# Key copies out of PSUM shared between ScalarE and VectorE in a linear attention

## Chip, cores and metric

The kernel runs on one core of one Trainium2 chip. The time is the device time of one launch in microseconds (us).

## What is computed

The whole kernel is four gated blocks on `x` (32 x 64 rows of 512, 2048 rows in all) with a context of the same shape; each block is a cross attention and a feed-forward part, added to `x` through tanh gates. The change lies in the last attention, which works on the layer-normalized rows as `q` and on the context as `k` and `v`, both as 32 batches of 64 channels by 512:

```python
qh = jnp.einsum('bcn,oc->bon', q, Wq).reshape(b, HEADS, DIM_HEAD, -1)
kh = jnp.einsum('bcn,oc->bon', k, Wk).reshape(b, HEADS, DIM_HEAD, -1)
vh = jnp.einsum('bcn,oc->bon', v, Wv).reshape(b, HEADS, DIM_HEAD, -1)
qh = jax.nn.softmax(qh, axis=-2) * SCALE          # over the 64 channels of a head
kh = jax.nn.softmax(kh, axis=-1)                  # over the 512 positions
context = jnp.einsum('bhdn,bhen->bhde', kh, vh)
out = jnp.einsum('bhde,bhdn->bhen', context, qh)
out = out.reshape(b, HIDDEN, -1)
out = jnp.einsum('bcn,oc->bon', out, Wo) + bo[None, :, None]
norm = jnp.maximum(jnp.sqrt(jnp.sum(out * out, axis=1, keepdims=True)), 1e-12)
return out / norm * g * np.sqrt(DIM)
```

## The kernel before

The kernel is written with one queue of instructions for each engine and semaphores between them. Its phases run one after another; the last attention (`attention3_phase`) is the last but one, ahead of the gated feed-forward phase.

The attention has 16 tiles of 128 rows (two batches each, told apart as r = 0 and r = 1). A tile passes through these steps. Each "quarter" below is one of four parts, with index m or n.

- `keys(t, m)`: TensorE makes a quarter of the keys (L2628, six matmuls into `k_ps`); VectorE takes the maxima (L2867, 128x1024); ScalarE takes the exponentials and their sums (L2778, two of 128x512), which sets `k_done`.
- `turn_keys(t, n)`: TensorE transposes a quarter of the exponentials (L2661, four transposes for each r) into a PSUM bank for each r; `keys_out(t, n)` copies each bank to `kt` (L2795); `context(t, n)` multiplies `kt` with the turned context (L2683) into `ctx_acc`.
- `queries(t, n)`: TensorE makes a quarter of the queries (L2639); VectorE takes the maxima for each head (L2873) and subtracts them (L2877, 128x1024); ScalarE takes the exponential (L2783, 128x1024, `queries` in its program); VectorE sums (L2883) and inverts (L2888), which is `sums`; GpSimd multiplies (L2581, `query_probs`).
- `turn_queries(t, m)` (L2650), `queries_out(t, m)` on ScalarE (L2789), `output(t, m)` (L2671): the same for the queries.
- `mixers` (L2696, then `m_t` by VectorE in two scalings at L2901), `squares` (L2706, `ssm` at L2911), `repeat` (L2715, `scaled` at L2918): smaller steps, once a tile. Also once a tile: `moments` (L2851 to L2856) and `normalized` (L2862) of the rows on VectorE, the power of the variance (`rstd`), the split of rows into two bf16 parts and the addition to `x` on GpSimd.

The transposes, `mixers`, `squares` and `repeat` all write into a ring of two PSUM banks. Their order is written out in the list `order`: the i-th user takes bank i modulo 2, and `wait_bank` makes TensorE wait until the user two places before has been read out. `count` says, for each user, which value the reader's semaphore has by then: `act_out` where ScalarE reads the bank, `dve_out` where VectorE does; `by_act` says which.

Every engine has a loop over the index T from 0 to 18, and in one index it works on new keys of tile T (A), turns the keys and makes the queries of tile T-1 (Bq), turns the queries of tile T-2 (C), and finishes tile T-3 (E). The order inside an index is written out by hand for every engine. TensorE's, for a full index, is: turn_keys 0, keys 0, turn_keys 1, queries 0, context 0, squares, context 1, mixers, turn_keys 2, keys 1, turn_queries 0, queries 1, context 2, output 0, turn_keys 3, keys 2, turn_queries 1, queries 2, context 3, repeat, output 1, turn_queries 2, keys 3, turn_queries 3, queries 3, output 2 and 3. ScalarE's is: queries 3, keys_out 0 and 1, output, keys 0, queries 0, keys_out 2, queries_out 0, keys 1, queries 1, keys_out 3, queries_out 1, keys 2, queries 2, queries_out 2, context_out, queries_out 3, keys 3. VectorE's stands in the diff's last part.

Of the kernel before, what the change touches and what calls it, by code (L numbers as in the profile page):

```python
# [16 lines left out]
ACT = mybir.ActivationFunctionType  # L17
# [2456 lines left out]
def attention3_phase(nc, env, d, start):  # L2474

    with ExitStack() as ctx:
# [52 lines left out]
                if 0 <= tile[name] < NT:  # L2529
                    order += [(name, tile[name], m, r) for r in range(2 if name in ("key", "query") else 1)]  # L2530
        at = {key: i for i, key in enumerate(order)}
        by_act = [key[0] in ("key", "query") for key in order]
        count = {key: sum(1 for j in range(i + 1) if by_act[j] == by_act[i]) for key, i in at.items()}

        def bank(key):
            return ring[at[key] % 2]
# [83 lines left out]
        def _(pe):  # L2620
# [55 lines left out]
            def context(t, n):  # L2676
                if n == 0:
                    pe.wait_ge(ct_in[t % 2], 16 * (t // 2 + 1))
                    if t:
                        pe.wait_ge(g_out, t)  # L2680
                pe.wait_ge(act_out, count["key", t, n, 1])
                for r in range(2):
                    last = nc.tensor.matmul(ctx_acc[HALF[r], :], ct[:, t % 2, n, HALF[r]], kt[:, n % 2, r, :],  # L2683
                                            start=(n == 0), stop=(n == NC - 1))
                if n == NC - 1:
                    last.then_inc(g_full, 1)
# [84 lines left out]
        @block.scalar  # L2771
        def _(act):
            def keys(t, m):
                if m == 0 and t >= 2:
                    act.wait_ge(ring_full, at["key", t - 2, 3, 1] + 1)
                act.wait_ge(kmax_ready, M3 * t + m + 1)
                for r in range(2):
                    nc.scalar.activation(kexp[:, t % 2, r, m, :], k_ps[:, r, :], ACT.Exp, bias=nmax[:, t % 2, r, m:m + 1],  # L2778
                                         accum_out=ksum[:, t % 2, r, m:m + 1]).then_inc(k_done, 1)

            def queries(t, n):
                act.wait_ge(q_moved, NC * t + n + 1)
                nc.scalar.activation(qe[:, t % 2, :, n, :], qe[:, t % 2, :, n, :], ACT.Exp).then_inc(qe_done, 1)  # L2783

            def queries_out(t, m):
                for r in range(2):
                    key = ("query", t, m, r)
                    act.wait_ge(ring_full, at[key] + 1)
                    nc.scalar.activation(qt[:, m % 2, r, :], bank(key)[:], ACT.Copy).then_inc(act_out, 1)  # L2789

            def keys_out(t, n):
                for r in range(2):
                    key = ("key", t, n, r)
                    act.wait_ge(ring_full, at[key] + 1)
                    nc.scalar.activation(kt[:, n % 2, r, :], bank(key)[:], ACT.Copy).then_inc(act_out, 1)  # L2795

            def output(t):
                act.wait_ge(o_full, t + 1)
                if t >= 2:
                    act.wait_ge(dve_out, count["repeat", t - 2, 0, 0])  # L2800
                if t:
                    act.wait_ge(ring_full, at["squares", t - 1, 0, 0] + 1)
                nc.scalar.activation(u[:, t % 2, :], acc[:], ACT.Identity, bias=cols[:, 0:1])
                nc.scalar.activation(sq[:], acc[:], ACT.Square, bias=cols[:, 0:1]).then_inc(u_out, 1)

            def context_out(t):
                act.wait_ge(g_full, t + 1)
                if t:
                    act.wait_ge(ring_full, at["mixers", t - 1, 0, 0] + 1)
                nc.scalar.activation(g[:], ctx_acc[:], ACT.Copy).then_inc(g_out, 1)  # L2810

            for T in range(NT + 3):
                A, Bq, C, E = T < NT, 1 <= T <= NT, 2 <= T < NT + 2, T >= 3
                if C:
                    queries(T - 2, 3)
                if Bq:
                    keys_out(T - 1, 0)
                    keys_out(T - 1, 1)
                if E:
                    output(T - 3)  # L2820
                if A:
                    keys(T, 0)
                if Bq:
                    queries(T - 1, 0)
                    keys_out(T - 1, 2)
                if C:
                    queries_out(T - 2, 0)
                if A:
                    keys(T, 1)
                if Bq:  # L2830
                    queries(T - 1, 1)
                    keys_out(T - 1, 3)
                if C:
                    queries_out(T - 2, 1)
                if A:
                    keys(T, 2)
                if Bq:
                    queries(T - 1, 2)
                if C:
                    queries_out(T - 2, 2)  # L2840
                if Bq:
                    context_out(T - 1)
                if C:
                    queries_out(T - 2, 3)
                if A:
                    keys(T, 3)

        @block.vector
        def _(dve):
# [15 lines left out]
            def keys(t, m):  # L2865
                dve.wait_ge(k_full, M3 * t + m + 1)
                nc.vector.tensor_reduce(nmax[:, t % 2, :, m], k_ps[:], AX.X, ALU.max, negate=True)\  # L2867
                    .then_inc(kmax_ready, 1)

            def queries(t, n):  # L2870
                dve.wait_ge(q_full, NC * t + n + 1)
                by_head = q_ps[:].rearrange("p r (h d) -> p r h d", h=H3)
                nc.vector.tensor_reduce(qmax[:, :, n, :], by_head, AX.X, ALU.max).then_inc(q_link, 1)  # L2873
                dve.wait_ge(q_link, NC * t + n + 1)
                if n == 0 and t >= 2:
                    dve.wait_ge(ring_full, at["query", t - 2, 3, 1] + 1)
                nc.vector.tensor_tensor(qe[:, t % 2, :, n, :].rearrange("p r (h d) -> p r h d", h=H3), by_head,  # L2877
                                        qmax[:, :, n, :].unsqueeze(3).broadcast_to([P, 2, H3, HD3]), ALU.subtract)\
                    .then_inc(q_moved, 1)

            def sums(t, n):
                dve.wait_ge(qe_done, NC * t + n + 1)
                nc.vector.tensor_reduce(qsum[:, n], qe[:, t % 2, :, n, :].rearrange("p r (h d) -> p r h d", h=H3),  # L2883
                                        AX.X, ALU.add).then_inc(sum_link, 1)
                dve.wait_ge(sum_link, NC * t + n + 1)
                if t:
                    dve.wait_ge(qp_ready, NC * (t - 1) + n + 1)
                nc.vector.reciprocal(rqsum[:, n], qsum[:, n]).then_inc(qr_ready, 1)  # L2888
# [5 lines left out]
            def mixers(t):  # L2894
                key = ("mixers", t, 0, 0)
                dve.wait_ge(rk_done, t + 1)
                dve.wait_ge(ring_full, at[key] + 1)
                if t:
                    dve.wait_ge(o_full, t)
                for r, src in enumerate((acc, bank(key))):  # L2900
                    last = nc.vector.scalar_tensor_tensor(  # L2901
                        m_t[:, r], src[:, 0:M3 * HD3].rearrange("p (m o) -> p m o", m=M3), float(HD3) ** -0.5,
                        rksum[:, t % 2, r].unsqueeze(2).broadcast_to([P, M3, HD3]), ALU.mult, ALU.mult)
                    last.then_inc(m_ready if r == 0 else dve_out, 1)
# [16 lines left out]
            for T in range(NT + 3):  # L2921
                A, Bq, C, E = T < NT, 1 <= T <= NT, 2 <= T < NT + 2, T >= 3
                if A:
                    keys(T, 0)
                if C:
                    sums(T - 2, 3)
                if Bq:
                    queries(T - 1, 0)
                    key_sums(T - 1)
                if E:  # L2930
                    squares(T - 3)
                if C:
                    mixers(T - 2)
                if A:
                    moments(T)
                    keys(T, 1)
                if Bq:
                    sums(T - 1, 0)
                    queries(T - 1, 1)
                if A:  # L2940
                    normalized(T)
                    keys(T, 2)
                if Bq:
                    sums(T - 1, 1)
                    queries(T - 1, 2)
                if E:
                    scaled(T - 3)
                if A:
                    keys(T, 3)
                if Bq:  # L2950
                    sums(T - 1, 2)
                    queries(T - 1, 3)
# [544 lines left out]
```

## Time and profile before

| | |
|---|---|
| median of 3 runs | 2623.2 us (2621.74 to 2623.68) |
| the profiled execution | 2622.39 us |
| its span | 2620.6 us, granted clock 0.96 |
| TensorE matmul busy | 2305.3 us, 88% |
| VectorE busy | 1859.2 us, 71% |
| ScalarE busy | 1300.1 us, 50% |
| GpSimd busy | 1093.6 us, 42% |

All traces are of one execution; times in them count from the start of its span. PE is TensorE, PEld its weight loads, DVE VectorE, ACT ScalarE, POOL GpSimd. The time of the execution is 1.8 us longer than the span. Matmul ends are modelled. An operation's recorded duration reaches a little into the start of the next on the same engine.

### The profile page before, as it was taken

How to read it: one execution, taken by the hardware profiler on the slowest of the kernel's cores; microseconds unless marked ns; L12 is line 12 of the kernel's file. 1: busy time of each engine (PE TensorE's matmuls, PEld its weight loads, DVE VectorE, ACT ScalarE, POOL GpSimd, SP SyncE). 2: the span in 40 equal slices, each digit the busy share in tenths (PEclk: the TensorE clock that was granted, in tenths of full speed). 3: DMA queues.
4: the chain of work that ended last, by engine and by line, in shares of the span. 5: the costliest groups of instructions: out<-in, count | busy, mean ns of one | idle time of the engine just before them, and what ended most of it. 6: DMA issues, size and time to landing. Idle time of an engine off the chain costs nothing. (4 is left out here: it accounts for less than half of the span.)

```text
span 2620.6 us, 42900 instructions
## 1 busy us (share of the span) xinstructions
PE 2305.3 (88%) x16316; PEld 1260.3 (48%) x16496; DVE 1859.2 (71%) x3032; ACT 1300.1 (50%) x2526; POOL 1093.6 (42%) x900
## 2 busy tenths in 40 slices
PE   2899999999999999778878896758988987899998
PEld 1555555555555555445535453324444444334444
DVE  6576767777676776557757986638888884887765
ACT  3344444444444444344524344646767764556665
POOL 2233333323233321213334442545565554466665
PEclk9999999999999999888979998879999998899999
DMA  4110101010101000110010000010000000210000
GB/s 169 41 41 2 41 2 42 1 41 2 41 2 41 1 33 1 36 48 25 9 63 5 9 1 31 1 39 25 17 20 22 17 13 2 85 61 17 17 17 17
DMA packets 25714, 72.01 MB, mean 27 GB/s; under 512 B 3170, under 2 KB 12002, under 8 KB 23324
## 3 DMA queue, kind: packets, MB, share of 16 engines
q1 hardware_dynamic: 25500, 69.14, 7.4%
q8 instruction: 137, 2.24, 0.4%
q14 instruction: 77, 0.63, 0.1%
HBM read 63.89 MB, written 4.19 MB: 26 GB/s over the span
## 5 line engine op out<-in xcount | busy, mean ns | idle before, releaser
L524 PE MATMUL a_ring<-a_w,a_ot 128*128 128x512 bf16 x1504 | 337.2, 381 | 2.0 <-issue 0.3
L450 PE MATMUL a_ring<-x_high,a_w 128*128 128x512 bf16 x961 | 296.9, 380 | 1.6
L3136 PE MATMUL f_ring<-f_xt,f_wgu 128*128 128x512 bf16 x877 | 229.6, 381 | 3.1 <-DVE f_part L3299 0.6
L3299 DVE SCALAR_TENSOR_TENSOR f_part<-f_ring,f_s_cols,f_part 128x512 f32<-128x512 f32 x224 | 167.9, 749 | 89.5 <-ACT f_part L3209 86.5
L524 PEld LDWEIGHTS a_ring<-a_w,a_ot 128*128 128x128 bf16 x1536 | 146.0, 98 | 175.0 <-issue 9.7
L392 POOL TENSOR_TENSOR a_q_r<-a_q_se,a_minus_half 128x16 f32<-128x16 f32 x32 | 92.8, 2900 | 328.6 <-DVE a_q_se L706 328.6
L3209 ACT ACTIVATE f_part<-f_ring,f_s_cols 128x512 f32<-128x512 f32 x224 | 153.2, 685 | 117.7 <-PE f_ring L3136 117.6
L3073 POOL TENSOR_TENSOR f_part<-f_part 128x512 f32<-128x512 f32 x112 | 159.4, 1424 | 117.8 <-DVE f_part L3299 117.8
L450 PE MATMUL a_ring<-x_low,a_w 128*128 128x512 bf16 x512 | 194.6, 380 | 1.8 <-issue 0.2
L434 PE MATMUL a_ring<-a_w,ctx_high 128*128 128x256 bf16 x1024 | 172.4, 275 | 25.0 <-DVE a_w L743 21.8
L581 ACT ACTIVATE a_sc<-a_sc 128x1024 f32<-128x1024 f32 x32 | 33.8, 1057 | 314.5 <-DVE a_sc L651 314.5
L3149 PE MATMUL f_out<-f_wd,f_h 128*128 128x512 bf16 x657 | 178.3, 379 | 4.4 <-POOL f_h L3078 3.2
L383 POOL TENSOR_TENSOR a_sc<-a_sc,a_rden 128x1024 f32<-128x1024 f32 x32 | 60.8, 1901 | 275.1 <-DVE a_rden L658 275.1
L2581 POOL TENSOR_TENSOR a_qe<-a_qe,a_rqsum 128x1024 f32<-128x1024 f32 x64 | 121.7, 1901 | 126.6 <-DVE a_rqsum L2888 126.6
L450 PEld LDWEIGHTS a_ring<-x_high,a_w 128*128 128x128 bf16 x1024 | 100.3, 98 | 120.6 <-issue 7.6
L669 DVE TENSOR_TENSOR a_q<-a_ring,a_q 128x512 bf16<-128x512 f32 x128 | 88.3, 690 | 85.9 <-ACT a_q L575 85.5
L434 PE MATMUL a_ring<-a_w,ctx_low 128*128 128x256 bf16 x512 | 140.8, 275 | 0.0
L574 ACT ACTIVATE a_q_sq<-a_ring 128x512 f32<-128x512 f32 x128 | 76.4, 597 | 124.9 <-PE a_ring L450 124.9
L3136 PEld LDWEIGHTS f_ring<-f_xt,f_wgu 128*128 128x128 bf16 x896 | 85.6, 98 | 108.4 <-issue 4.7
L2867 DVE TENSOR_REDUCE a_nmax<-a_k 128x2 f32<-128x1024 f32 x64 | 78.3, 1223 | 71.1 <-PE a_k L2628 71.0
L434 PEld LDWEIGHTS a_ring<-a_w,ctx_high 128*128 128x128 bf16 x1024 | 98.5, 99 | 51.7 <-issue 22.6
L2783 ACT ACTIVATE a_qe<-a_qe 128x1024 f32<-128x1024 f32 x64 | 67.7, 1057 | 95.5 <-DVE a_qe L2877 95.5
(378 smaller groups left out, 5490.5 us busy)
## 6 DMA issues: line engine op xcount, KB each, us to landing
staged<-in_w SPq DMA_DIRECT2D x8, 2560.0 KB, 23.1
staged<-in_f_w SPq DMA_DIRECT2D x14, 768.0 KB, 4.0
x_res<-in_x SPq DMA_DIRECT2D x4, 1024.0 KB, 10.1
ctx_f<-in_ctxT SPq DMA_DIRECT2D x4, 1024.0 KB, 14.7
e_c_f<-in_ctx SPq DMA_DIRECT2D x8, 512.0 KB, 3.4
last_rows_f<-in_ctx SPq DMA_DIRECT2D x16, 256.0 KB, 2.9
last_ct<-in_ctxT SPq DMA_DIRECT2D x16, 256.0 KB, 2.7
out_x<-x_res SPq DMA_DIRECT2D x16, 256.0 KB, 2.0
```

The costliest lines, as they stand in the source:

```text
L392: nc.gpsimd.tensor_tensor(q_r[:], q_se[:], minus_half[:], ALU.pow).then_inc(rq_ready, 1)
L434: last = nc.tensor.matmul(out[:, j * KVCOLS:(j + 1) * KVCOLS], env.ct[a][:, c, t * P:(t + 1) * P], wg[b][:, WKV0 + c * KVCOLS:WKV0 + (c + ...
L450: last = nc.tensor.matmul(out[:], wg[a][:, cols:cols + HD0], env.xt[b][:, c, (k % NS) * W:(k % NS + 1) * W], start=(c == 0 and i == 0), st ...
L524: last = nc.tensor.matmul(out[:], ot[a][:, h, t * P:(t + 1) * P], wg[b][:, WO0 + h * D:WO0 + (h + 1) * D], start=(h == 0 and i == 0), stop ...
L669: nc.vector.tensor_tensor(q[1][:, :, h, :], bank(n, k, QI + h)[:].rearrange("p (b s) -> p b s", s=S), q[0][:, :, h, :], ALU.subtract)\
L2581: nc.gpsimd.tensor_tensor(e, e, rqsum[:, n].unsqueeze(3).broadcast_to([P, 2, H3, HD3]), ALU.mult)\
L2867: nc.vector.tensor_reduce(nmax[:, t % 2, :, m], k_ps[:], AX.X, ALU.max, negate=True)\
L3073: nc.gpsimd.tensor_tensor(part[:, s % 2, i, 0, :], part[:, s % 2, i, 0, :], part[:, s % 2, i, 1, :], ALU.add).then_inc(summed, 1)
L3136: last = nc.tensor.matmul(bank(key)[:], wgu[:, c, i, k * P:(k + 1) * P], xt[p][:, n % 2, k, :], start=(p == 0), stop=(p == 1))
L3149: last = nc.tensor.matmul(out_ps[t][:], h[a][:, s % 3, t * P:(t + 1) * P], wd[b][:, c, :], start=(c == 0 and p == 0), stop=(c == C3 - 1 an ...
L3209: nc.scalar.activation(part[:, s % 2, i, k // 2, :], bank(key)[:], ACT.Copy, scale=s_cols[:, c, i, k:k + 1]).then_inc(act_out, 1)
L3299: nc.vector.scalar_tensor_tensor(acc, bank(key)[:], s_cols[:, s % C3, i, k:k + 1], acc, ALU.mult, ALU.add).then_inc(dve_out, 1)
```

## The change

`keys_out` is split between two engines. For every quarter, ScalarE copies the bank of r = 0 as before; the bank of r = 1 is copied by VectorE, with a `tensor_copy`. `by_act` now names the queries and the keys of r = 0 alone, so TensorE waits on `dve_out` for the banks with keys of r = 1, and `context` waits on both semaphores. In VectorE's order the four copies of an index stand behind keys 0, ahead of queries 0, behind mixers and ahead of queries 1.

```diff
-        by_act = [key[0] in ("key", "query") for key in order]
+        by_act = [key[0] == "query" or key[0] == "key" and key[3] == 0 for key in order]
...
-                pe.wait_ge(act_out, count["key", t, n, 1])
+                pe.wait_ge(act_out, count["key", t, n, 0])
+                pe.wait_ge(dve_out, count["key", t, n, 1])
...
             def keys_out(t, n):
-                for r in range(2):
-                    key = ("key", t, n, r)
-                    act.wait_ge(ring_full, at[key] + 1)
-                    nc.scalar.activation(kt[:, n % 2, r, :], bank(key)[:], ACT.Copy).then_inc(act_out, 1)
+                key = ("key", t, n, 0)
+                act.wait_ge(ring_full, at[key] + 1)
+                nc.scalar.activation(kt[:, n % 2, 0, :], bank(key)[:], ACT.Copy).then_inc(act_out, 1)
...
+            def keys_out(t, n):
+                key = ("key", t, n, 1)
+                dve.wait_ge(ring_full, at[key] + 1)
+                nc.vector.tensor_copy(kt[:, n % 2, 1, :], bank(key)[:]).then_inc(dve_out, 1)
...
                 if A:
                     keys(T, 0)
+                if Bq:
+                    keys_out(T - 1, 0)
                 if C:
                     sums(T - 2, 3)
                 if Bq:
+                    keys_out(T - 1, 1)
                     queries(T - 1, 0)
                     key_sums(T - 1)
                 if E:
                     squares(T - 3)
                 if C:
                     mixers(T - 2)
+                if Bq:
+                    keys_out(T - 1, 2)
                 if A:
                     moments(T)
                     keys(T, 1)
                 if Bq:
                     sums(T - 1, 0)
+                    keys_out(T - 1, 3)
                     queries(T - 1, 1)
                 if A:
                     normalized(T)
```

## Rows read from the trace of the kernel before

**Rows 1.** Windows, steady part: us, busy time (x count) by engine, PEclk, DMA share, GB/s

```profile
1790.00:2167.00 377.00, 338.50 (x2570) 170.76 (x2568) 313.11 (x402) 266.44 (x526) 218.36 (x161) 1.00 0.06 18
```

**Rows 2.** Timeline of VectorE, two indices: start, us, line, operation [idle before <-releaser]

```profile
1951.65 0.42 DVE L2901 SCALAR_TENSOR_TENSOR a_m_t<-a_acc,a_rksum 128x256 f32<-128x256 f32 x1 [1.23 <-issue]
...
1979.74 0.42 DVE L2901 SCALAR_TENSOR_TENSOR a_m_t<-a_acc,a_rksum 128x256 f32<-128x256 f32 x1 [1.23 <-issue]
```

**Rows 3.** Waits of TensorE, 1790 to 2167: us in total, times, longest us

```profile
PE a_ring L2650 <- ACT a_kt L2795: 17.2, 14, 1.2
PE a_ring L2661 <- ACT a_kt L2795: 15.3, 13, 1.2
```

**Rows 4.** Timeline around turn_keys 3 and turn_queries 1 of one index

```profile
1956.47 1.16 DVE L2873 TENSOR_REDUCE a_qmax<-a_q 128x16 f32<-128x1024 f32 x1
...
1957.45 1.09 PE L2661 MATMUL a_ring<-ident,a_kexp 128*128 128x128 f32 x8
1957.67 1.23 DVE L2877 TENSOR_TENSOR a_qe<-a_q,a_qmax 128x1024 f32<-128x1024 f32 x1
...
1958.47 0.82 PE L2628 MATMUL a_k<-last_rows,last_w 64*128 64x512 bf16 x6
...
1958.93 1.06 ACT L2783 ACTIVATE a_qe<-a_qe 128x1024 f32<-128x1024 f32 x1 [2.01 <-DVE a_qe L2877]
...
1959.89 1.06 ACT L2795 ACTIVATE a_kt<-a_ring 128x512 f32<-128x512 f32 x2
...
1960.52 1.14 PE L2650 MATMUL a_ring<-ident,a_qe 128*128 128x128 f32 x8 [1.23 <-ACT a_kt L2795]
```

**Rows 5.** Timeline around keys 1, turn_keys 0 and turn_keys 1

```profile
1953.92 1.23 DVE L2867 TENSOR_REDUCE a_nmax<-a_k 128x2 f32<-128x1024 f32 x1 [0.50 <-PE a_k L2628]
...
1955.06 1.21 DVE L2883 TENSOR_REDUCE a_qsum<-a_qe 128x16 f32<-128x1024 f32 x1
...
1970.88 1.09 PE L2661 MATMUL a_ring<-ident,a_kexp 128*128 128x128 f32 x8
...
1973.32 1.06 ACT L2795 ACTIVATE a_kt<-a_ring 128x512 f32<-128x512 f32 x2
...
1973.95 1.14 PE L2661 MATMUL a_ring<-ident,a_kexp 128*128 128x128 f32 x8 [1.22 <-ACT a_kt L2795]
...
1975.89 1.23 DVE L2873 TENSOR_REDUCE a_qmax<-a_q 128x16 f32<-128x1024 f32 x1 [0.48 <-PE a_q L2639]
```

**Rows 6.** Lines: copies and one arithmetic operation of 128x512 out of PSUM

```profile
L2795 ACT ACTIVATE a_kt<-a_ring x128: 577/590/598, 1754.6 to 2183.9; 128x512 f32<-128x512 f32 x128
...
L2452 DVE COPY f_w_srow<-f_r x1: 692/692/692, 1621.1 to 1621.1; 128x512 f32<-128x512 f32 x1
...
L3299 DVE SCALAR_TENSOR_TENSOR f_part<-f_ring,f_s_cols,f_part 128x512 f32<-128x512 f32 x224 | 167.9, 749 | 89.5 <-ACT f_part L3209 86.5
```

**Rows 7.** Timeline of TensorE in the indices T = 1 and T = 16

```profile
1767.17 0.82 PE L2639 MATMUL a_q<-last_w,last_rows 64*128 64x512 bf16 x6 [1.22 <-DVE a_qe L2877]
...
2181.73 1.09 PE L2661 MATMUL a_ring<-ident,a_kexp 128*128 128x128 f32 x8
...
2184.08 1.14 PE L2650 MATMUL a_ring<-ident,a_qe 128*128 128x128 f32 x8 [1.26 <-ACT a_kt L2795]
```

**Rows 8.** Windows and TensorE's timeline behind three pauses

```profile
1625.00:1629.00 4.00, 1.32 (x9) 0.84 (x8) 3.86 (x8) 1.89 (x3) 0.45 (x1) 1.00 0.40 131
...
1627.76 1.27 PE L2304 MATMUL f_t<-ident,f_h 128*128 128x128 f32 x8 [2.68 <-ACT f_h L2353]
...
1703.00:1710.00 7.00, 5.46 (x17) 2.54 (x19) 2.87 (x5) 3.70 (x8) 2.17 (x3) 0.76 0.00 0
...
1703.91 1.27 PE L2304 MATMUL f_t<-ident,f_h 128*128 128x128 f32 x8 [2.67 <-ACT f_h L2353]
...
1773.00:1780.00 7.00, 4.86 (x23) 2.52 (x24) 5.52 (x6) 4.86 (x9) 3.61 (x3) 0.53 0.02 7
...
1775.89 1.97 PE L2661 MATMUL a_ring<-ident,a_kexp 128*128 128x128 f32 x8 [1.88 <-ACT a_kexp L2778]
```

## Prediction

> **What bounds the kernel now.** I read the windows view of the stage first, to see which engine is full; then the list of waits, to see who holds whom up; then the timeline of one tile, to see which event each wait really ends on.
>
> The last attention runs from 1736 to 2220 us. In its steady part TensorE is busy 338.5 of 377 us (90%), VectorE 313.1 (83%), ScalarE 266.4 (71%), at full granted clock [rows 1]. So TensorE sets the time, with small pauses. One loop index takes 28.09 us: the first `m_t` scaling of two neighbouring indices starts at 1951.65 and 1979.74 [rows 2].
>
> TensorE's pauses in the steady part are two per index: 17.2 us over 14 before the turned queries and 15.3 us over 13 before the turned keys, both released by ScalarE's key copies [rows 3]. The reader should ask of both: first or second copy of the pair? The timeline answers. The pair of ScalarE copies at 1959.89 takes 1.06 us together, one copy 0.59, and TensorE resumes at 1960.52, which is 0.63 after the pair's start and before the second copy ends. At the other place the pair starts at 1973.32 and TensorE resumes at 1973.95, 0.63 again [rows 4, 5, 6]. Both pauses end on the first copy, r = 0, which stays on ScalarE. What makes that copy late is ScalarE's own order: the query exponential stands ahead of it and waits 2.01 us for VectorE's subtraction [rows 4].
>
> **The change part by part.**
>
> *Off ScalarE.* 64 copies at 0.59 us [rows 6], 4 per index, 0.47 us of queue time each (two take 1.06). ScalarE has 29% free, and the pauses of TensorE hang on copies that stay, so this alone is worth nearly nothing: at most the 0.05 us by which the transposes after a pause are longer (1.14 against 1.09) [rows 4], under 2 us in all.
>
> *Onto VectorE.* 64 copies of 128x512 f32 out of PSUM. The trace has this very operation once, 692 ns; the same size on ScalarE is 590 [rows 6]. Back to back, VectorE's next instruction starts some 0.08 before the recorded end (1953.92 with 1.23 is followed at 1955.06 [rows 5]), so I take 0.61 of queue time, 0.69 until a waiter goes. Bounds are 0.59 and 0.75 (its two-operand arithmetic of that size, the last of [rows 6]), which move the sum by 2 us. The Trainium skill, "VectorE: DVE Perf Modes", in its section on the TRN2 errata, gives 120 plus the elements at 0.96 GHz for VectorE out of PSUM and 172 plus the elements at 1.2 GHz for ScalarE, so 658 against 570 ns, an estimate from that page. The trace agrees on the order (692 against 590); by the page's figure a copy would be 0.03 us cheaper, 2 us in all. Four copies are 2.4 us an index on an engine that is idle 17% of 28.09, so some 4.8 us, of it [rows 1]; VectorE's load alone isn't the bound.
>
> *Where the four stand in VectorE's order.* Set the start of `turn_keys(T-1, 0)` (1970.88) as time 0 of an index.
>
> Copy 0 follows `keys(T, 0)`: queue 3.03 to 3.64, its half ready at 3.72. TensorE wants that bank after its r = 0 transposes, about 3.60, so it loses 0.15. The sums behind it go from 3.03 to 3.64. Copy 1 goes right behind at 5.05; the query maxima start at 5.66 instead of 5.01, having had 0.48 of idle time ahead [rows 5]. The subtraction is ready by 8.14; `m_t`, which waits for TensorE with 1.23 to spare, moves only with TensorE (9.01 for 8.86). Free so far, but for the 0.15.
>
> Copy 2 stands behind `m_t` and waits for `turn_keys(T-1, 2)`, whose second half must first wait for `m_t`: full at 10.52. VectorE idles 0.8, then copies to 11.13. Behind it are the moments (1.1 us), then `keys(T, 1)`, which starts at 12.21 for 11.13, and `sums(T-1, 0)`, ended at 14.76. The exponentials of keys 1 end at 14.92, and TensorE asks for them at `keys(T, 2)`, 15.83: covered, with 0.9 to spare. GpSimd gets the variance 1.6 us later and has rstd by 12.8, wanted after 18.
>
> Copy 3 is the costly one. It is put before `queries(T-1, 1)`, but its transposes stand on TensorE behind the queries 1, `context` 2 and `output` 0. They start at 14.81 (14.66 with the 0.15), full 1.13 later at 15.94. VectorE, free at 14.76, waits there 1.2 us with the query work behind it. Then by rows 4 and 5 the chain is:
>
> - copy 3: 15.94, next instruction 16.55
> - query maxima: 16.55, subtraction 17.79 (1.20 to 1.26 apart; I take 1.24)
> - ScalarE's exponential 1.26 later, 19.05, since ScalarE's order has `queries(T-1, 1)` ahead of `keys_out(T-1, 3)`
> - its copy of half 0 another 0.96 later, 20.01
> - `turn_queries(T-2, 1)` on TensorE 0.63 later, 20.64
>
> In the trace of before that last event is at 17.73. So 2.9 us later, the first 0.15 included. TensorE finishes `keys(T, 2)` at 16.6 and stands 4.0 us instead of 1.2. Behind it, everything to the end of the index is set by TensorE again: queries 2 are full at 22.5 when VectorE is free at 22.5, and the subtraction of queries 3 comes out 0.21 after the next index's start, as before. So nothing is won back and the index takes about 31.0 us.
>
> Number of indices: T = 2 to 15 are whole, 14 x 2.9 = 40.6. T = 16 has no new keys: turned keys at 2181.73, full 2182.86, copy to 2183.47, then 1.24 + 1.26 + 0.96 + 0.63 gives 2187.56 where 2184.08 stands: 3.5 [rows 7]. T = 1 has no queries to turn; there the copies push VectorE's subtraction back by three copies less a little idle time, 1.8, and `queries` 2 at 1767.17 already waits for it [rows 7]. Sum 45.9. I allow 6 either way for a replay.
>
> *TensorE's clock.* Up to here all at full level. The 4 us pause is new. In the stage before this one TensorE stops 2.67 us, and in 1703 to 1710, just behind, the granted clock is 0.76, a mix of its two levels (1.2 and 2.4 GHz). In this stage, after short work between pauses, 0.53 stands in 1773 to 1780, with eight transposes at 1.97 for 1.09 [rows 4, 8]. A pause of 2.68 us at 1625 to 1628 passed with the clock at 1.00 [rows 8]. So falls are likely, not sure, at 4.0 us. Price of one: behind the 2.67 us pause 0.24 x 7 us, 1.7 for a TensorE that is busy all through, and by its 5.46 busy of the 7 only 1.3; at 1773 to 1780 0.47 of its 4.86 busy, 2.3, of which the eight transposes alone show 0.88. TensorE will be busy behind the new pause, so I take 1.7. TensorE has no slack behind the pause, so it counts in full: 15 x 1.7 = 25.5. Bounds 0 and 15 x 2.3.
>
> The Trainium skill, "TensorE: Matmul & The Clock Gate", section "What's actually happening", says the half-rate clock is the default and activity lifts it. By that page each long pause would be answered by a stretch at half rate; the trace agrees at most of its pauses of this size, not at all.
>
> Sum: 45.9 + 25.5 = 71.4 on the profiled execution's 2622.4 us (span 2620.6), 2693.8. The median shown is 0.8 above that execution; I give 2694.
>
> **The rivals.**
>
> *The clock holds* (0.20). The same stall at full level: 2622.4 + 45.9 = 2668. For it: the pause at 1625 to 1628 that cost nothing.
>
> *VectorE doesn't have to wait at copy 3, only to copy* (0.09). If TensorE ran 1.2 us ahead, copy 3 would go at 14.76 and the chain would be late by 1.7, not 2.9: 14 x 1.7 + 5 = 29, so 2651, up to 25 more with a falling clock. Against it: TensorE's work between copy 2's transposes and copy 3's is fixed and at full level.
>
> *Faster: the pauses are for the second half* (0.03). If TensorE's bank waits ended on the copies that move away, the steady part's 17.2 + 15.3 = 32.5 us would go, and the time would be 2590. It decides on one thing: whether TensorE resumes after the first or the second copy of a pair. The 0.63 at both places says the first.
>
> *Nothing moves* (0.02): both engines hide it all, 2622. It would need VectorE's query work at index time 13.68 to have 1.4 us of room, and the exponential behind it has none (2.01 us of waiting).
>
> *Two falls of the clock an index, or VectorE held up further* (0.06): the 7 us at 0.53 show that the clock can stay down through more than one burst of work. At twice 1.7, 3.4 us an index, it is 2622.4 + 45.9 + 51 = 2719. Against it: TensorE has ten unbroken microseconds of work behind the pause.
>
> **How the numbers follow.** The forecast has 0.60. The range takes in the clock's bounds (2668 to 2703) and the replay's 6 us: 2660 to 2712, which holds forecast and first rival and part of the second. 0.2% (5 us) is about what a measurement of this kernel can tell from no change. Faster 0.03, within it 0.02, slower 0.95.
>
> **What would show it.** A gap on VectorE of about 1.2 us before the copy that precedes the second query maxima; a pause of about 4 us on TensorE before `turn_queries` 1, released by a ScalarE key copy; index length 31.0 us at full clock, 32 to 33 with falls; granted clock under 1.00 in the steady part; the copy at about 0.69; the waits at `turn_keys` 1 still about 1.2. I am wrong if the index stays at 28 us, if the wait at `turn_queries` 1 names VectorE, or if copy 3's transposes are full before VectorE asks.

## The result

The changed kernel takes 2706.17 us (median of 4 runs, 2705.8 to 2706.94), the kernel before 2623.44 (4 runs): a ratio of 1.0315, 95% interval 1.0297 to 1.0333. The change costs 82.7 us. Granted clock over the whole span is 0.94 for 0.96.

First the steady part again, as windows: the same stretch of 377 us as in [rows 1] and, below it, three neighbouring indices.

```profile
1790.00:2167.00 377.00, 310.54 (x2189) 155.67 (x2180) 292.81 (x390) 203.92 (x398) 183.87 (x136) 0.91 0.05 16
2020.19:2053.77 33.58, 27.98 (x194) 13.94 (x194) 25.72 (x34) 17.97 (x36) 16.34 (x12) 0.90 0.06 17
2053.77:2086.04 32.27, 26.66 (x194) 13.55 (x194) 25.63 (x35) 17.96 (x36) 16.35 (x12) 0.95 0.05 17
2086.04:2119.18 33.14, 27.53 (x194) 13.63 (x194) 25.72 (x34) 17.96 (x36) 16.35 (x12) 0.90 0.05 17
```

TensorE, VectorE and ScalarE are all less busy than before, VectorE too (292.8 for 313.1), though it has more to do in an index, because fewer indices fit into the 377 us. The granted clock is 0.91 for 1.00, and an index takes 32.3 to 33.6 us where [rows 2] have 28.09. The waits of TensorE in those 377 us say where:

```profile
PE a_ring L2650 <- ACT a_kt L2795: 47.9, 12, 4.0
PE a_ring L2661 <- ACT a_kt L2795: 12.9, 11, 1.2
```

Against [rows 3], the wait before turn_keys 1 is what it was, 1.2 us each time; the wait before turn_queries 1 went from 1.2 to 4.0. The timeline of one index shows how it comes about.

```profile
2011.27 1.09 PE L2661 MATMUL a_ring<-ident,a_kexp 128*128 128x128 f32 x8
...
2014.30 0.68 DVE L2884 COPY a_kt<-a_ring 128x512 f32<-128x512 f32 x1
2014.34 1.35 PE L2661 MATMUL a_ring<-ident,a_kexp 128*128 128x128 f32 x8 [1.22 <-ACT a_kt L2795]
...
2016.31 0.63 DVE L2884 COPY a_kt<-a_ring 128x512 f32<-128x512 f32 x1
...
2020.19 0.42 DVE L2906 SCALAR_TENSOR_TENSOR a_m_t<-a_acc,a_rksum 128x256 f32<-128x256 f32 x1 [0.73 <-DVE a_rksum L2897]
...
2021.70 0.69 DVE L2884 COPY a_kt<-a_ring 128x512 f32<-128x512 f32 x1 [0.75 <-PE a_ring L2661]
...
2023.31 1.22 DVE L2867 TENSOR_REDUCE a_nmax<-a_k 128x2 f32<-128x1024 f32 x1
...
2025.69 0.25 DVE L2893 RECIPROCAL a_rqsum<-a_qsum 128x16 f32<-128x16 f32 x1
...
2025.99 1.09 PE L2661 MATMUL a_ring<-ident,a_kexp 128*128 128x128 f32 x8
...
2027.12 0.69 DVE L2884 COPY a_kt<-a_ring 128x512 f32<-128x512 f32 x1 [1.18 <-PE a_ring L2661]
2027.73 1.22 DVE L2873 TENSOR_REDUCE a_qmax<-a_q 128x16 f32<-128x1024 f32 x1
...
2028.97 1.23 DVE L2877 TENSOR_TENSOR a_qe<-a_q,a_qmax 128x1024 f32<-128x1024 f32 x1
...
2030.23 1.06 ACT L2784 ACTIVATE a_qe<-a_qe 128x1024 f32<-128x1024 f32 x1 [4.22 <-DVE a_qe L2877]
...
2031.20 0.58 ACT L2795 ACTIVATE a_kt<-a_ring 128x512 f32<-128x512 f32 x1
...
2031.83 1.97 PE L2650 MATMUL a_ring<-ident,a_qe 128*128 128x128 f32 x8 [3.99 <-ACT a_kt L2795]
...
2033.73 1.46 PE L2639 MATMUL a_q<-last_w,last_rows 64*128 64x512 bf16 x6
```

Read it from the end. TensorE waited 3.99 us for ScalarE's copy; ScalarE waited 4.22 for VectorE's subtraction (2.01 in [rows 4]); VectorE had waited 1.18 for TensorE's transposes of quarter 3 (copy 3, at 2027.12), with the maxima and that subtraction behind the wait. The chain runs through all three engines, and none of them is full in it. Then TensorE starts at the lower of its two clock levels: 1.97 for eight transposes, 1.46 for six query products, where [rows 4] have 1.14 and 0.82 for the like.

### The profile page after: what moved, and what is told of

Its sections match the earlier page's. It is cut to its first block and busy times, and to the rows that moved or that the text cites. A ratio compares the mean times of both kernels' runs of the same rounds, so it can differ in the third digit from the quotient of the medians.

```text
span 2704.0 us, 43143 instructions
## 1 busy us (share of the span) xinstructions
PE 2364.0 (87%) x16496; PEld 1280.0 (47%) x16496; DVE 1896.6 (70%) x3096; ACT 1272.1 (47%) x2462; POOL 1095.1 (40%) x900
## 5 line engine op out<-in xcount | busy, mean ns | idle before, releaser
L524 PE MATMUL a_ring<-a_w,a_ot 128*128 128x512 bf16 x1536 | 344.1, 381 | 0.0
L450 PE MATMUL a_ring<-x_high,a_w 128*128 128x512 bf16 x1024 | 315.5, 380 | 0.0
L2650 PE MATMUL a_ring<-ident,a_qe 128*128 128x128 f32 x512 | 85.2, 319 | 61.9 <-ACT a_kt L2795 60.7
```

The lines of the kernel that those rows point to most:

```text
L450: last = nc.tensor.matmul(out[:], wg[a][:, cols:cols + HD0], env.xt[b][:, c, (k % NS) * W:(k % NS + 1) * W], start=(c == 0 and i == 0), st ...
L524: last = nc.tensor.matmul(out[:], ot[a][:, h, t * P:(t + 1) * P], wg[b][:, WO0 + h * D:WO0 + (h + 1) * D], start=(h == 0 and i == 0), stop ...
L2650: last = nc.tensor.transpose(bank(key)[:, n * P:(n + 1) * P], qe[:, t % 2, r, n, m * P:(m + 1) * P], env.ident[:])
```

## The experiments

Each was timed against the kernel before on the same chip; its median there was 2622.8 to 2624.0 us. The "index" is the distance between the first `m_t` scalings of neighbouring indices, as in [rows 2]. The first `m_t` scaling of the stage stands in T = 2, the last in T = 17; the distances quoted are those between T = 3 and T = 15, unless another is named.

**Copy 3 behind the query work.** In VectorE's order of the changed kernel:

```diff
-                    keys_out(T - 1, 3)
                     queries(T - 1, 1)
+                    keys_out(T - 1, 3)
```

> The changed kernel with VectorE's copy 3 moved behind the subtraction of queries 1. Place theory: VectorE no longer waits 1.18 us with the query work behind it. The query maxima still start 1.08 us later than before the change, because copy 2 pushes keys 1 back, so turn_queries 1 comes 1.1 us later than before: an index of about 29.2 us at full clock against 28.09 before and some 33.0 after, 2640 to 2655 us in all; TensorE's pause before turn_queries 1 falls from 3.99 to about 2.3 us, where the clock may or may not fall. Load theory (four more copies on VectorE are the cost, wherever they stand): within 10 us of the changed kernel's 2706.

2656.2 us, ratio 1.0123 (1.0106 to 1.0140), 1 us above the range expected. The pause before turn_queries 1 is 2.07 us, and the index 29.22 where the clock holds and 30.54 where it falls. One line's place takes back 50 of the 83 us, with all 64 copies still on VectorE.

```profile
2007.78 0.68 DVE L2884 COPY a_kt<-a_ring 128x512 f32<-128x512 f32 x1
2007.89 1.06 ACT L2784 ACTIVATE a_qe<-a_qe 128x1024 f32<-128x1024 f32 x1 [2.30 <-DVE a_qe L2877]
...
2009.49 1.09 PE L2650 MATMUL a_ring<-ident,a_qe 128*128 128x128 f32 x8 [2.07 <-ACT a_kt L2795]
```

VectorE's copy no longer waits, and runs beside the exponential that TensorE's pause depends on.

**Copy 3 back on ScalarE**, the other three shared:

```diff
-        by_act = [key[0] == "query" or key[0] == "key" and key[3] == 0 for key in order]
+        by_act = [key[0] == "query" or key[0] == "key" and (key[3] == 0 or key[2] not in (0, 1, 2)) for key in order]
```

and both `keys_out` and `context` follow it.

> The changed kernel with the second half of quarter 3 alone given back to ScalarE; quarters 0 to 2 stay shared. Place theory: the same as moving copy 3 back, an index of about 29.2 us and 2640 to 2655 us, since what remains is copy 2's push of 1.08 us. Load theory: a quarter of the copies gone takes back a quarter of the loss, 2706 - 21 = 2685 us.

2655.4 us, ratio 1.0118 (1.0101 to 1.0135), 0.4 us above the range expected. In the time of the kernel this is the same as moving it: for copy 3 it matters little who makes it, and much where the wait stands. By load it would have been 2685. The index is 29.00 where the clock holds, so 0.22 shorter than with copy 3 moved; it holds in two of the twelve indices here and in four there.

**Copy 3 alone on VectorE**, the same edit with `(3,)`:

> The kernel before with the second half of quarter 3 alone copied by VectorE, ahead of queries 1; quarters 0 to 2 on ScalarE. Place theory: VectorE waits here longer (2.1 us, as it is free sooner), copies at 15.8 on the index's time, and turn_queries 1 comes at 20.5 against 17.7: an index 2.75 us longer at full clock and another 2.0 for the clock, so 2690 to 2700 us. Load theory: a quarter of the loss, 2623 + 21 = 2644 us.

2698.8 us, ratio 1.0284 (1.0267 to 1.0301), within the range expected. The pauses are 3.99 and the index 32.2 to 33.6, as with all four. One copy of four, put there, is enough for 76 of the 83 us. (The effects don't add: without copy 3's wait the kernel still loses 33 us, and as copies 0 and 1 alone cost 5, most of that comes with copy 2. With copy 3 ahead of queries 1, VectorE waits 2.02 us for it where nothing else is moved and 1.18 in the changed kernel, so this wait covers the other delay.)

**Copies 0 and 1 alone on VectorE**, the same edit with `(0, 1)`:

> The kernel before with the second halves of quarters 0 and 1 alone copied by VectorE. Place theory: these two lie in VectorE's idle time; the index grows by 0.1 us or so, apart from the first ones, where the clock is low and TensorE waits for VectorE's first copies: 2624 to 2630 us, index 28.1 to 28.2. The missing 1.1 us of the kernel with copy 3 moved is then copy 2's. Load theory: half of the four copies' cost, which by that kernel (33 us for four) is 16: 2640 us.

2629.4 us, ratio 1.0022 (1.0012 to 1.0032). The index is 28.15, so in the steady part these two cost 0.06 us; most of the 5 us lies at the start of the stage (the first `m_t` stands at 1786.85 for 1784.36, and the next index is 27.49 for 26.85) and at its end. The kernel with copy 3 back on ScalarE differs from this one by copy 2 alone, and its index at full clock is 29.00: copy 2's push is 0.85 us. VectorE's timeline agrees. In the changed kernel the maxima of keys 1 start 12.04 us after turn_keys 0, where they stood at 11.13, so 0.91 later, of which 0.06 belongs to copies 0 and 1; 1.08 was worked out. No run has copy 2 alone on VectorE. The 29.22 with copy 3 moved holds 0.22 more, which the place of copy 2 doesn't explain; what makes it wasn't tested.

**The pause filled.** TensorE adds products with a tile of zeros, which GpSimd sets once ahead of the stage, to `ctx_acc` during the pause:

```diff
+                if C and Bq:
+                    for i in range(16):
+                        nc.tensor.matmul(ctx_acc[HALF[i % 2], :], nothing[:], w[0][:, 0, :], start=False, stop=False)
                 if C:
                     turn_queries(T - 2, 1)
```

> The changed kernel with 16 matmuls of 128x512 bf16 by a tile of zeros, added to the context accumulator (they change no value), issued by TensorE between keys 2 and turn_queries 1 of the indices 2 to 16, about 3.5 us at full clock, inside the pause of 3.99. Clock theory: TensorE stays at full clock, the granted clock of the steady part is 1.00, an index is 31.0 us and not 33.0, and the time is 2706 - 15 x 2.0 = 2676 us, near 2677. If instead the lower clock behind the pause costs nothing, or the index is long for another reason, the time stays at 2706; if the matmuls get in the way, it is longer.

2675.6 us, ratio 1.0200 (1.0183 to 1.0217). Its windows and its timeline in the pause:

```profile
1800.00:2160.00 360.00, 316.55 (x2436) 158.44 (x2436) 297.86 (x395) 209.91 (x412) 187.43 (x137) 1.00 0.06 19
```

```profile
2010.52 0.82 PE L2630 MATMUL a_k<-last_rows,last_w 64*128 64x512 bf16 x6
2011.28 1.92 PE L2757 MATMUL a_ctx_acc<-last_w,a_nothing 128*64 128x512 bf16 x16
2015.34 1.09 PE L2652 MATMUL a_ring<-ident,a_qe 128*128 128x128 f32 x8 [2.15 <-ACT a_kt L2801]
```

Turn_queries 1 comes just as late, 4.06 us after the filling products start at 2011.28; only the clock differs, 1.00 for 0.91, and eight transposes take 1.09 for 1.97. The index is 30.86 or 30.87 twelve times in a row. So the 82.7 us split on this measurement: some 30 (2706.2 - 2675.6) are what the clock loses behind the pauses, some 52 are the rest. The rest is mostly waits, but not all: at the two ends of the stage the clock is low in this kernel as well (0.73 in 1736 to 1790, 0.90 in the interval into T = 16, which is 33.77 us). From the first `m_t` in T = 2 to that in T = 16 the changed kernel lost 70.6 us, and 28.2 of them came back here. (The 16 products took 1.92 us and not the 3.5 I had reckoned: 0.12 each, so those to the two halves of the output seem to run beside each other; that was enough.)

**ScalarE's order in the changed kernel.** The chain runs through ScalarE because its query exponential stands ahead of its key copy:

```diff
                 if Bq:
-                    queries(T - 1, 1)
                     keys_out(T - 1, 3)
+                    queries(T - 1, 1)
```

> The changed kernel with that edit of ScalarE's order at quarter 3. The chain I gave runs VectorE's wait, copy, maxima, subtraction, then ScalarE's exponential, then its copy of half 0. If ScalarE's order is a link of it, turn_queries 1 comes at once (16.6 on the index's time instead of 20.6) and the 4 us pause goes; TensorE then waits for the subtraction before queries 2 (some 1.4 us), and VectorE, with its own waits of 0.8 and 1.2, sets the index: 29.5 to 30.6 us at full clock, 2650 to 2670 us. If the loss came through VectorE alone: no change from 2706.

2667.0 us, ratio 1.0164 (1.0147 to 1.0181), index 30.45, in some 32. The 4 us pause is gone and 39 us with it, so ScalarE's order is a link. TensorE's largest waits in 1800 to 2140 are then for two later works of VectorE, the reading of the repeated norms (`scaled`, `a_vec`) and the subtraction of queries 1 (`a_qe`):

```profile
PE a_ring L2650 <- DVE a_vec L2923: 19.6, 10, 2.0
PE a_q L2639 <- DVE a_qe L2877: 15.4, 11, 1.4
```

**The same edit in the kernel before**, which has all copies on ScalarE:

> The kernel before, all copies on ScalarE, with one edit in ScalarE's order: the key copies of quarter 3 ahead of the exponential of queries 1 and not behind it. If what holds the bank is ScalarE's order and not its load, TensorE's pause of 1.23 us before turn_queries 1 goes; what comes late next is unknown (the repeat's bank, read by VectorE, before turn_queries 2). 0.6 to 1.2 us an index, 2605 to 2614 us. Rival: the pause moves to that next place whole, 2623.

2617.2 us, ratio 0.9975 (0.9965 to 0.9986). Faster, but by 6.8 us and not the 9 to 18 expected: of the 1.23 us, 0.75 came back as a wait for the ring bank of `repeat`. The index is 27.71.

**And quarter 0's key copies ahead of the exponential of queries 3**, on top:

> The same, and also the key copies of quarter 0 ahead of the exponential of queries 3, which should take the other pause (1.22 us before turn_keys 1): 2588 to 2605 us. Rival: VectorE sets the index then (its work is some 24 us of 28) or the pause moves: no better than with the one edit.

2603.6 us, ratio 0.9913 (0.9896 to 0.9930), at the upper end of the range expected; index 26.56 (`m_t` at 1944.25 and 1970.82). Both pauses released by the key copies are gone. This beats both kernels, without a copy moved between engines. TensorE's largest waits in 1800 to 2140 are now:

```profile
PE a_ring L2650 <- DVE a_vec L2919: 8.9, 12, 0.7
PE a_ring L2661 <- DVE a_m_t L2902: 4.5, 13, 0.4
```

**Sharing with both orders mended** (copy 3 later, ScalarE's key copies first):

> Both halves of the lesson together: the copies shared as in the changed kernel, copy 3 behind the subtraction of queries 1, and ScalarE's key copies of quarters 0 and 3 ahead of its query exponentials. Place theory: no 4 us pause, no fall of the clock; but the two pauses that sharing could have shortened are gone already by ScalarE's order, and VectorE carries 2.4 us of copies and 0.8 of waiting for copy 2 more, so it sets the index: 27.5 to 28.8 us, 2615 to 2640 us, slower than the unshared kernel with ScalarE's order mended (2603.6). Rival: sharing pays once the order is right, 2604 or less.

2645.1 us, ratio 1.0082 (1.0065 to 1.0099). The sign is as expected, the size isn't: the index is 29.22, above 28.8, with the clock at 1.00, and the time 5 us above the range. TensorE's largest waits in 1800 to 2140 are all for VectorE:

```profile
PE a_ring L2650 <- DVE a_vec L2924: 16.1, 11, 1.5
PE a_ring L2661 <- DVE a_kt L2885: 16.0, 12, 1.3
PE a_ring L2650 <- DVE a_kt L2885: 6.1, 12, 0.5
```

The wait for copy 0 (1.33 us in each index) is again one of place: the copy stands behind the maxima of the next keys. The wait for `a_vec` (0.7 in the unshared kernel, 1.5 here) looks like one of load: from copy 2 to that reading VectorE works without a gap, with copy 3 among its work. No run tells the two apart. The kernel without sharing and with the same order on ScalarE has none of the copy waits and is 41.6 us faster.

**The last pause** of that faster kernel, with `scaled` (the reading of the repeated norms) put between the maxima and the subtraction of queries 2:

> The unshared kernel with ScalarE's order mended, and VectorE's reading of the repeated norms put between maxima and subtraction of queries 2: TensorE's remaining pause of 0.75 us before turn_queries 2, released by that reading, should shorten by the 1.2 us of the subtraction, so go: an index of 25.9 us for 26.56 and 2592 to 2597 us. Rival: the subtraction, 0.7 later, holds something up in turn: 2603.

2605.4 us, ratio 0.9936 (0.9919 to 0.9952): no gain, the rival was right. The wait for `a_vec` went, and another took its place one step on, because the subtraction, now later, makes ScalarE's copy of the turned queries later:

```profile
1958.87 1.14 PE L2650 MATMUL a_ring<-ident,a_qe 128*128 128x128 f32 x8 [1.00 <-ACT a_qt L2789]
```

## Why the prediction was right, and where it was off

The prediction said 2694 us, slower by 71; it is 2706.2, slower by 83, inside the range of 2660 to 2712. The mechanism was the one forecast, but three terms of the sum were too small: the clock behind a pause and the two ends of the stage. With the upper bound given for the clock the sum comes to 2703; that the time still lies in the range is owed to the 6 us allowed for the replay, which held much better than that.

*Nothing gained on ScalarE.* Right: the wait before turn_keys 1 is 1.22 as in [rows 5], and it ends on ScalarE's copy, the first of the pair, which hadn't moved.

*Cost of a copy.* 0.69 where VectorE had waited ahead of it and 0.63 to 0.68 elsewhere, against the 0.69 taken from one row in [rows 6].

*The order on VectorE.* The replay held, with each event up to 0.17 us early. From turn_keys 0 at 2011.27, the index reads: copy 0 at 3.03 (3.03 worked out), copy 1 at 5.04 (5.05), `m_t` 8.92 (9.01), copy 2 at 10.43 (10.52), keys 1 at 12.04 (12.21), turn_keys 3 at 14.72 (14.81), copy 3 at 15.85 (15.94), subtraction 17.70 (17.79), exponential 18.96 (19.05), ScalarE's copy 19.93 (20.01), turn_queries 1 at 20.56 (20.64). What was a little too dear is copy 0: TensorE was to lose 0.15, and with copies 0 and 1 alone the index grows by 0.06. The experiments then showed what the trace alone couldn't: that the wait is the cause (moved or given back, 50 us return), and that ScalarE's order is a link.

*An index at full clock.* 2.9 us longer was forecast; the filled pause shows 30.87 - 28.09 = 2.78.

*The clock, mis-sized.* 1.7 us an index was taken. The regular indices take 33.0 on average (32.3, 33.1, 33.6 in turn), so 2.1 above 30.87. The fall was put down as likely, not sure; it came every time: each of the 15 pauses of 3.99 to 4.75 us before turn_queries 1 was followed by transposes at 1.94 to 1.97. The Trainium skill, "TensorE: Matmul & The Clock Gate", section "What's actually happening", has the low clock as the default that activity lifts; the trace agrees at each of the pauses.

*The two ends, mis-sized.* The first `m_t` scaling of the stage comes 6.1 us later (1790.46 for 1784.36) where 1.8 stood for T = 1. TensorE is at the lower clock in much of that stretch (granted 0.64 in 1736 to 1790); it waited 0.88 for VectorE's copy 0, which stood behind the maxima of the next keys, and 2.04 for the subtraction of queries 1 where [rows 7] have 1.22:

```profile
1758.08 1.11 PE L2661 MATMUL a_ring<-ident,a_kexp 128*128 128x128 f32 x4 [0.88 <-DVE a_kt L2884]
...
1771.07 1.13 PE L2639 MATMUL a_q<-last_w,last_rows 64*128 64x512 bf16 x6 [2.04 <-DVE a_qe L2877]
```

How much of the 6.1 is the copies' isn't settled. The kernel with the pause filled has the same work in the same order up to that point, its granted clock there is 0.73, and its first `m_t` stands at 1788.29, 2.2 us earlier.

From the first `m_t` in T = 2 to that in T = 16 it is 462.6 us for 392.0, so 70.6 over 14 indices where 64.4 was forecast; the interval into T = 16 alone is 34.88, as the clock fell behind the pause before turn_keys 1 too (1.98 us there, and eight transposes at 1.97). From the `m_t` of T = 16 to the end of the kernel 6.7 us were lost, for 5.2. Together 6.1 + 70.6 + 6.7 = 83.4, the difference of the two spans.

*The rivals.* "The clock holds" gave 2668; the kernel that makes it hold runs at 2675.6. "Faster, if TensorE waits for the second half" is refuted by the wait before turn_keys 1, which stayed at 1.22 with the second copy gone from ScalarE. Two falls of the clock in one index are seen once, into T = 16; VectorE "held up further" isn't seen. "Only to copy" isn't seen either: VectorE waited 1.18 us at copy 3.

## What to carry to other kernels

Each engine here works through its list in order, so a wait holds up all that stands behind it: before a piece of work is moved to an engine with idle time, place it on that engine's own timeline and ask when its input is ready and whose input is queued behind it. A pause of the leading engine that ends on a copy says nothing yet about who makes the copy; look at what stood ahead of it on its own engine, since putting it first was worth 20 us here and sharing it cost 83. And a pause of some microseconds on TensorE has to be priced twice, once for its length and once for the clock behind it.

## What the chip showed that I had not expected

- Products with a stationary tile of zeros keep TensorE's clock up: 16 of them, 1.92 us in a pause of 4.06, and the granted clock stayed at 1.00 over 360 us (1800 to 2160), for some 30 us of the kernel's time.
- With pauses of 2.07 us the clock fell in some indices and not in others of the same kernel: 29.22 us and 30.54 for the same work. At 3.99 and more it fell in all of them.
- Sixteen products of 128x512 bf16 onto two halves of 64 output partitions, in turn, took 1.92 us, 0.12 each. Twelve of the same size that fill the output take 2.76 in the trace of the kernel before, 0.23 each:

```profile
1519.28 2.76 PE L1888 MATMUL a_ring<-a_wo,a_y 128*128 128x512 bf16 x12
```
